# Adding W inside the factor products: identity products on TensorE in place of A + I on VectorE

## The diff under test

AI[0] to AI[4] and the five calls of `plus_eye` go away. `factor(u, k)` for k < 5 first adds W to psW with four products of 512 columns, whose stationary tile is a 64x64 block of the identity (two with the quadrants of even heads, two with those of odd ones), and then accumulates the 32 products with A[k] on top. The identity products wait for W alone, the others for A[k] too. Factor 5, whose sum with I is taken straight from PSUM, stays as it was.

```diff
@@ -239,7 +239,7 @@
         v_tm = [sb(pa, f"vt{b}", [128, 1024]) for b in range(3)]
         g_sb = sb(pa, "g_sb", [128, 1024])
         A = [sb(pa, f"A{k}", [128, 1024]) for k in range(5)]
-        AI = [sb(pa, f"AI{k}", [128, 1024]) for k in range(6)]
+        AI5 = sb(pa, "AI5", [128, 1024])
         B = [sb(pa, f"B{k}", [128, 1024]) for k in range(5)]
         W = [sb(pa, f"W{k}", [128, 1024]) for k in range(2)]
         Wf = sb(pa, "Wf", [128, 1024])
@@ -624,7 +624,7 @@
             def power_b(u, k):
                 if k == 1:
                     if u > 0:
-                        t.wait_ge(s_ai, 6 * u)
+                        t.wait_ge(s_ai, u)
                 elif k < 4:
                     t.wait_ge(s_a, 4 * u + k)
                 power(u, k - 1, A, B, psX, 64, s_pb)
@@ -635,15 +635,36 @@
                     t.wait_ge(s_w, 6 * u + k)
                 elif u > 0:
                     t.wait_ge(s_m, u)
-                t.wait_ge(s_ai, 6 * u + k + 1)
+
+                def w_old(r, h):
+                    if k == 0:
+                        return k_tm[u % 3][r:r + 64, h * 64:h * 64 + 64]
+                    return W[(k + 1) % 2][r:r + 64, hrow(h) * 64:hrow(h) * 64 + 64]
+
+                if k < 5:
+                    for par in range(2):
+                        for half in range(2):
+                            r, c = half * 64, (half if par == 0 else 1 - half) * 64
+                            if k == 0:
+                                old = k_tm[u % 3][:, :].rearrange("p (a b c) -> p b a c", a=8, b=2)[r:r + 64, par, :, :]
+                            else:
+                                old = W[(k + 1) % 2][r:r + 64, par * 512:par * 512 + 512]
+                            t.matmul(psW[c:c + 64, par * 512:par * 512 + 512], ident_bf[r:r + 64, r:r + 64], old,
+                                     start=True, stop=False, tile_position=(r, c), skip_group_check=True)
+                if k == 0:
+                    t.wait_ge(s_mask, 2 * u + 1)
+                elif k < 5:
+                    t.wait_ge(s_a, 4 * u + k)
+                else:
+                    t.wait_ge(s_ai, u + 1)
+                left = A[k] if k < 5 else AI5
                 for h in range(NH):
                     hr = hrow(h)
                     for s in range(2):
                         r, c = home(h, s, k) * 64, home(h, s, k + 1) * 64
-                        w_old = (k_tm[u % 3][r:r + 64, h * 64:h * 64 + 64] if k == 0
-                                 else W[(k + 1) % 2][r:r + 64, hr * 64:hr * 64 + 64])
-                        ins = t.matmul(psW[c:c + 64, hr * 64:hr * 64 + 64], AI[k][r:r + 64, hr * 64:hr * 64 + 64], w_old,
-                                       start=True, stop=True, tile_position=(r, c))
+                        ins = t.matmul(psW[c:c + 64, hr * 64:hr * 64 + 64], left[r:r + 64, hr * 64:hr * 64 + 64],
+                                       w_old(r, h), start=(k == 5), stop=True, tile_position=(r, c),
+                                       skip_group_check=True)
                 ins.then_inc(s_pw, 1)
 
             def state_m(e):
@@ -838,13 +859,6 @@
                     v.wait_ge(s_tx, t)
                 v.tensor_scalar(xn_tm[:], xbuf(t)[:], mv[:, 0:1], rstd[:, 1:2],
                                 ALU.subtract, ALU.mult).then_inc(s_xn, 1)
-
-            def plus_eye(u, k):
-                if k == 0:
-                    v.wait_ge(s_mask, 2 * u + 1)
-                else:
-                    v.wait_ge(s_a, 4 * u + k)
-                v.tensor_tensor(heads(AI[k][:, :]), heads(A[k][:, :]), by_mask(eye2), ALU.add).then_inc(s_ai, 1)
 
             def factor(u, k):
                 v.wait_ge(s_pw, 6 * u + k + 1)
@@ -879,16 +893,13 @@
                 state = 0 <= e < NT - 1
                 if state:
                     v.wait_ge(s_pa, 5 * e + 5)
-                    v.tensor_tensor(heads(AI[5][:, :])[:, :, 0:32], heads(psX)[:, :, 0:32],
+                    v.tensor_tensor(heads(AI5[:, :])[:, :, 0:32], heads(psX)[:, :, 0:32],
                                     eye2[:, 0:32].unsqueeze(1).broadcast_to([128, 16, 32]), ALU.add).then_inc(s_ai, 1)
                     factor(e, 4)
                 if i + 2 < NT:
                     stats(i + 2)
                 if state:
                     factor(e, 5)
-                if solve:
-                    plus_eye(u, 0)
-                    plus_eye(u, 1)
                 if state:
                     v.wait_ge(s_pm, e + 1)
                     if e > 0:
@@ -915,9 +926,7 @@
                     v.tensor_add(RHS[:, :].rearrange("p (b a c) -> p b a c", b=2, a=8),
                                  v_tm[u % 3][:, :].rearrange("p (a b c) -> p b a c", a=8, b=2),
                                  psY.rearrange("p (b a c) -> p b a c", b=2, a=8)).then_inc(s_rhs, 1)
-                    plus_eye(u, 2)
                     factor(u, 1)
-                    plus_eye(u, 3)
                 if proj:
                     v.wait_ge(s_tk, i + 1)
                     v.tensor_copy(k_fm[i % 3][:], psT).then_inc(s_kfm, 1)
@@ -935,7 +944,6 @@
                     choice_stats(v, env, 3)
                 if solve:
                     factor(u, 3)
-                    plus_eye(u, 4)
                 if ends:
                     x1_half(e, 1)
                 if i + 2 < NT:
@@ -950,7 +958,7 @@
                     prep.on(v.tensor_scalar_mul(nega[:], ab_sb[:, 0:8], -0.5))
                     prep.on(v.tensor_scalar_mul(b01[:], ab_sb[:, 8:16], 0.2))
                     v.wait_ge(s_const, NCONST)
-                    prep.on(v.tensor_copy(heads(AI[5][:, :]), by_mask(eye2)))
+                    prep.on(v.tensor_copy(heads(AI5[:, :]), by_mask(eye2)))
                     assert prep.n == PREP
                 if i == NT + 1:
                     choice_stats(v, env, 1)
```

## The computation

```python
def t_step(M, kv):
    k_t, v_t = kv
    Mk = jnp.einsum('bhde,bhe->bhd', M, k_t)
    forget = Mk[..., :, None] * k_t[..., None, :]
    write = v_t[..., :, None] * k_t[..., None, :]
    return (M - alpha * forget + beta * write, None)

def chunk_step(M, qkv):
    qi, ki, vi = qkv
    scores = jnp.einsum('bhid,bhjd->bhij', qi, ki) * scale
    scores = jnp.where(mask, -jnp.inf, scores)
    attn = jax.nn.softmax(scores, axis=-1)
    attn_out = jnp.einsum('bhij,bhjd->bhid', attn, vi)
    mem_out = jnp.einsum('bhid,bhde->bhie', qi, M)
    chunk_out = attn_out + 0.1 * mem_out
    kv = (jnp.moveaxis(ki, 2, 0), jnp.moveaxis(vi, 2, 0))
    M, _ = jax.lax.scan(t_step, M, kv)
    return (M, chunk_out)
```

## The kernel as it stood

| | |
|---|---|
| time, median of 3 runs | 1464.16 us (1463.7 to 1466.13) |
| the profiled execution's own time; its span | 1462.97 us; 1461.4 us (core 2) |
| spans of the 8 cores | 1449.1 to 1461.4 us |
| busy over the span: PE, VectorE, ScalarE, GpSimd | 77%, 78%, 55%, 47% |
| busy from 600 to 700 us: PE, VectorE, ScalarE, GpSimd | 79.06, 85.50, 51.87, 66.70 us |
| granted TensorE clock from 600 to 700 us | 0.93 of full |
| AI<-A sums (L847), whole run | x155, 298.3 us busy |
| waits of VectorE for psW at L851, whole run | 38.6 us |

### Profiler output for the unedited kernel

How to read it: one execution, slowest core, us unless ns; L and a number is a source line. 1 busy time by engine, 2 the same in 40 slices (tenths; PEclk the granted TensorE clock), 3 DMA queues, 4 the chain that set the end, 5 groups by cost and what they waited for, 6 DMA issues and landing times. The chain is left out here.

```text
span 1461.4 us, 68757 instructions; the slowest of 8 cores (1449.1 to 1461.4 us)
## 1 busy us (share of the span) xinstructions
PE 1121.1 (77%) x29322; PEld 748.1 (51%) x29536; DVE 1135.5 (78%) x1341; ACT 797.6 (55%) x1178; POOL 686.9 (47%) x564
## 2 busy tenths in 40 slices
PE   1668778878888778777877888776568878987798
PEld 0445555555555455555555555544334456643675
DVE  2189888899988888888889898788568568795676
ACT  0155555545555445555544555554328867488775
POOL 3276666675767765666766576677311000011000
PEclk9799999999999999999998999999667889988999
DMA  9821222221222221222222222111325284842947
GB/s 163 139 41 39 47 48 42 49 45 42 47 50 49 43 44 39 43 49 45 49 43 44 40 48 50 29 32 34 69 62 180 77 272 133 254 147 78 285 117 236
DMA packets 75160, 122.14 MB, mean 84 GB/s; under 512 B 13408, under 2 KB 38000, under 8 KB 74864
## 3 DMA queue, kind: packets, MB, share of 16 engines
q1 hardware_dynamic: 48128, 92.30, 20.6%
q0 software_dynamic: 26736, 25.44, 13.1%
HBM read 117.93 MB, written 41.94 MB: 109 GB/s over the span
## 5 line engine op out<-in xcount | busy, mean ns | idle before, releaser
L847 DVE TENSOR_TENSOR AI<-A,eye 128x1024 bf16<-128x1024 bf16 x155 | 298.3, 1941 | 0.0
L851 DVE CAST W<-psW 128x1024 bf16<-128x1024 f32 x155 | 188.6, 1217 | 40.2 <-PE psW L645 38.6
L406 ACT CAST A<-psXY 128x1024 bf16<-128x1024 f32 x124 | 125.5, 1012 | 126.3 <-PE psXY L600 126.2
L508 PE MATMUL psD<-wk_sb,xnf 128*128 128x512 bf16 x450 | 149.4, 476 | 37.6 <-issue 13.7
L645 PE MATMUL psW<-W,AI 64*64 64x64 bf16 x4960 | 76.6, 202 | 119.4 <-DVE AI L847 104.1
L365 POOL TENSOR_TENSOR sq_sb<-kraw 128x1024 f32<-128x1024 f32 x32 | 64.7, 2023 | 202.7 <-ACT kraw L414 202.7
L426 ACT CAST o_fm<-psXY 128x1024 bf16<-128x1024 f32 x32 | 32.4, 1011 | 209.6 <-PE psXY L702 209.6
L545 PE MATMUL psD<-xnf,wq_sb 128*128 128x128 bf16 x2048 | 135.2, 222 | 15.0 <-DMA wq_sb<-wqT 6.4
L410 ACT CAST B<-psXY 128x1024 bf16<-128x1024 f32 x124 | 126.0, 1016 | 34.9 <-PE psXY L600 34.9
L1130 POOL TENSOR_TENSOR psel<-permT_sb,gmask_sb 128x256 bf16<-128x256 bf16 x32 | 19.8, 620 | 255.1 <-DVE permT_sb L1362 218.3
L545 PEld LDWEIGHTS psD<-xnf,wq_sb 128*128 128x128 bf16 x2048 | 120.0, 99 | 32.0 <-issue 20.9
(11 more groups left out here) (139 smaller groups left out, 2566.5 us busy)
## 6 DMA issues: line engine op xcount, KB each, us to landing
out<-ring SPq DMA_DIRECT2D x64, 256.0 KB, 3.5
ring<-f1d SPq DMA_DIRECT2D x56, 256.0 KB, 4.2
ring<-f2d SPq DMA_DIRECT2D x56, 256.0 KB, 5.2
xy<-x SPq DMA_DIRECT2D x68, 128.0 KB, 2.4
f1d<-f1w POOLq DMA_DIRECT2D x128, 64.0 KB, 2.5
f2d<-f2w POOLq DMA_DIRECT2D x128, 64.0 KB, 2.5
x1d<-x1b SPq DMA_DIRECT2D x64, 128.0 KB, 2.7
xy<-x1d SPq DMA_DIRECT2D x32, 256.0 KB, 3.5
```

What stands on the lines that cost most here:

```text
L406: s.copy(A[k][:], src).then_inc(s_a, 1)
L508: ins = t.matmul((psD0, psD1)[hf][:, :], xn_fm[i % 2][:, kc * 128:(kc + 1) * 128], wk_sb[:, kc * 1024 + hf * 512:kc * 1024 + hf * 512 + 51 ...
L847: v.tensor_tensor(heads(AI[k][:, :]), heads(A[k][:, :]), by_mask(eye2), ALU.add).then_inc(s_ai, 1)
L851: v.tensor_copy((Wf if k == 5 else W[k % 2])[:], psW[:, 0:1024]).then_inc(s_w, 1)
```

## Timing with the edit

Run time went down by 3.2%.

| | before | after |
|---|---|---|
| time, median of 4 runs each | 1463.93 us | 1417.93 us (1415.44 to 1420.42) |
| ratio | | 0.9683, 95% interval 0.9662 to 0.9704 |
| spans of the 8 cores | 1449.1 to 1461.4 us | 1395.1 to 1415.0 us |
| PE, VectorE, ScalarE, GpSimd busy | 77%, 78%, 55%, 47% | 82%, 65%, 57%, 48% |
| granted TensorE clock, 200 to 900 us | 0.93 | 0.98 |

The kernel is 46 us faster. It sits in the attention: the start of its scores' products recurs every 31.73 us before and every 30.22 us after (mean of 28 iterations), and 31 x 1.51 is 47 us.

What follows compares the result with a forecast made beforehand. TensorE's fixed order, with its waits, was taken to set the attention's period of 31.7 us. 31 x (2.7 us regained - 1.5 us added) = 37 us, rounded down somewhat, gave 1430 us, range 1402 to 1460.

Steps and rivals of the forecast that it cites:

- TensorE's fixed order, with its waits: In the attention's 31 solves: claimed to set the iteration's period of 31.7 us, with TensorE busy 79 of 100 us.
- TensorE's wait of 3.7 us at factor 4: Factor 4's wait for AI[4], once per iteration: the one large wait on TensorE, 3.7 us each, to be removed.
- The normalisation sticks in its stead: On VectorE, L839 may stick to about 609 us in the sum's place, delaying W for factor 5: 1 us new wait.
- The identity products: Four products of 512 columns in each of five factors: about 0.45 us a factor, 2.3 an iteration, 1.5 after filling gaps.
- two quadrants run at once: On TensorE, read from 32 tiles of 64 columns in 0.45 us; four identity products then cost about 0.45 us.
- 2.7 us regained: Per iteration: factor 4's wait of 3.7 us goes, less 1 us of new wait for W at factor 5.
- 1.5 us added: Per iteration on TensorE: identity products of 2.3 us, less what fills perhaps a third of some 3 us of gaps.
- The rounding, for stretches held by ScalarE's copies: The 37 us gain was rounded down somewhat, as stretches behind the wait may already be held by ScalarE's copies: 1430 us.
- The other side: 512-column identity products don't overlap: 4.8 us an iteration against 3.7 regained, 34 us slower, 1498 us; slower by over 0.2%: 0.10.

## Looking back

### Why the prediction was right, and where its terms were off

- **The main cause.** The kernel became 46 us faster because one of the five sums on VectorE, the one for AI[4], no longer stands still behind GpSimd's masks. It took about 6 us once an iteration, where the other four took 0.68 us in the median. That GpSimd holds it is read from the times: 27 of 31 such sums ended 0.6 us after the same GpSimd instruction had begun, which then took 2.38 us instead of 1.91. It alone is enough: with only this sum taken from PSUM in the old kernel, the time was 1411.6 us against 1461.9, and the sum took 1.2 us each time. And it alone undoes the change: put back into the changed kernel, with its result unused and nobody waiting for it, it brought the time to 1470.3 us. The other four, put back, left it at 1412.5 us.
- **Where it cost time: half right.** The prediction held that TensorE's fixed order, with its waits, sets the period, and took TensorE's wait of 3.7 us at factor 4 as the loss. That wait did go (queries to factor 4: 4.49 to 1.10 us), but it was one face of a longer chain: stuck instruction, normalisation, copy of W, copy of Wf on VectorE, then the state products on TensorE. With the sum put back and nobody waiting for it, factor 4 started at once and the 52 us were lost all the same, in waits for the copies of x1 (the layer's input plus the attention's output) and of W behind it. From the scores' products to the state products it takes 19.2 us before, 17.0 after. The Trainium skill's page "SBUF — State Buffer", section "Who interferes with whom", says that a VectorE instruction with two SBUF inputs contends with a GpSimd instruction that reads SBUF, that one in a two-port mode contends with GpSimd, and that whoever issues first holds the shared ports for its whole instruction while the other fully blocks. The traces agree as to the operands: the sums with both inputs in SBUF took 0.67 to 7.28 us before the change, the one with an input in PSUM 1.2 us always. They differ as to the length: a stuck instruction stayed blocked past the end of the GpSimd instruction beside which it had started. Whether the normalisation runs in a two-port mode isn't visible in any run here.
- **The normalisation sticks in its stead: right.** It was forecast to stay until about 609 us in the old timeline, with 1 us of new wait at factor 5. It takes 3.6 to 4.3 us instead of 1.5 to 1.8, and the wait there is 1.3 us. Another 0.6 us came between factor 5 and the state products (2.6 to 3.2 us), which the prediction hadn't counted: mostly the half clock behind that wait, told below. That bound is why no more than 46 us came: with the normalisation moved ahead of the masks, where it took 0.80 us, the kernel took 1384.3 us.
- **The identity products: a term mis-sized.** They were put at 0.45 us a factor, from "two quadrants run at once", and with a third of that hidden at 1.5 us an iteration. The next product starts 0.22 us behind the four, and 32 such products in a row took 1.92 us, 0.06 each, a quarter of the 0.24 of one 128-wide product with 512 columns: all four quadrants ran at once. The 0.45 us of 32 small tiles, on which the estimate leaned, shows their number more than their columns: 32 tiles of 32 columns took 0.43 us, 32 of 128 columns 0.64. The Trainium skill's page "TensorEngine Tiling (Array Packing)", section "The Solution", names four independent 64×64 tiles; the trace agrees with those 1.92 us. By that pace five an iteration are 34 us in all; with them left out the kernel was 17 us faster, 0.55 us an iteration, and the gain lay where three of the five are, between the state products and the next scores.
- **The clock: a term left out.** Behind the old wait TensorE ran at half clock (0.50 granted) for over 4 us, and the eight products there took 2.83 us instead of 1.94. The prediction hadn't counted the 0.9 us. There it was mostly hidden: with the wait partly filled with work the average clock rose from 0.93 to 0.98 and the time was 1465.5 us, no better. After the change the half clock stands where it is less hidden, behind the new wait at factor 5. In 9 of 31 iterations of the slowest core the stretch from factor 5 to the state products took 3.7 to 4.3 us at a mean granted clock of 0.58 to 0.71, against 2.5 to 2.6 us at full clock; it followed waits of 1.6 to 3.3 us, while three waits of 1.7 to 2.1 us left the clock at full. With the normalisation moved ahead of the masks, this wait and nearly all of these stretches were gone, so the 34 us that the move brought hold both; no run parts them.
- **The sum: inside the range, in part by luck.** Forecast were 2.7 us regained and 1.5 us added, 1.2 us an iteration and, rounded, 1430 us; measured were 1.51 us and 1417.9. Both terms were too large, and the errors offset each other. With the identity products left out, the changed kernel was 63 us faster than before, so 2.0 us an iteration came back, not 2.7, for all that the half clock behind the old wait was gone as well; the products took 0.55 us of it, not 1.5. The rounding, for stretches held by ScalarE's copies, was not tested. The other side (no overlap of the quadrants, 1498 us) didn't come about: the products overlapped fourfold.

### What to carry to other kernels

When one of several like instructions on VectorE takes many times what the others take, look at what GpSimd runs beside it before counting engine load: reading one input from PSUM, or moving the instruction ahead of GpSimd's stretch, can be worth more than removing the rest. Whoever stands next in VectorE's queue with the same kind of operands takes the stuck one's place, so ask which instruction that is and what hangs on the copies behind it. A wait that the profile shows on TensorE may be only where a delay surfaces; put the suspected instruction back with nobody waiting for it, and see whether the time comes back.

### What was not expected of the hardware

- A stuck VectorE instruction isn't served in the first gap of GpSimd. The fifth sum at 602.50 us in the kernel before was started during one GpSimd instruction (a mask), stayed through the next two (with DMA issues of 0.54 us between all of them) and ended 0.6 us into the fourth, which itself took 2.39 us instead of 1.91. At that same point ended 27 of the 31 such sums, 20 of the 23 normalisations that took over 3 us after the change, and 28 of the 30 unused sums put back there. Why that gap and not the earlier ones is open.
- Four 64x64 quadrants take products of 512 columns at once: 1.92 us for 32.
- One idle stretch of 4 us on TensorE left the granted clock at 0.50 for the next 4.6 us. In the run with the filled wait, the clock fell to 0.51 only after the first 0.8 us of renewed work. After the change, waits of 1.6 to 3.3 us at factor 5 were followed by half clock in 9 of 31 iterations, and three waits of 1.7 to 2.1 us were not.
